# First attention: fp16 halves of the exponentials, turned by DMA transposes in place of TensorE's

## The chip, the cores and the metric

The program runs on the eight cores of one Trainium2 chip. Each core computes all of one batch's first attention, and its own quarter of the tokens later on; the cores don't talk to each other. The metric is the device time of the slowest core in microseconds (us). A core has TensorE (PE in the profile; PEld its weight loads), VectorE (DVE), ScalarE (ACT), GpSimd (POOL) and SyncE (SP), whose queue issues all DMAs here, and 16 DMA engines.

## The reference

Four blocks follow one another, each with a residual and a norm before and after it. The first, which the change touches, is a causal attention with 16 heads of 128 on 2 x 1024 tokens of 256:

```
q = rope(heads(x @ Wq.T + bq)); k = rope(heads(x @ Wk.T + bk)); v = heads(x @ Wv.T + bv)
scores  = einsum('bhqd,bhkd->bhqk', q, k) / sqrt(128)
scores  = where(causal, scores, min)
weights = softmax(scores, axis=-1)
context = einsum('bhqk,bhkd->bhqd', weights, v)
out     = merge(context) @ Wo.T + bo
```

Then come a gated feed-forward block with ternary weights, an attention with 32 small heads, and a second gated feed-forward block.

## The kernel before

Matmuls run on fp16 pairs: each fp32 operand is a high part (a cast) and a low part (the rest), and a product is three matmuls, hi x hi, hi x lo, lo x hi. `attention_0` is one block of hand-written instruction lists, one per engine, which meet through semaphores. The 16 heads (units `u`) follow one another; a head has eight steps `p`, one for each row of 128 queries. `ORDER` takes the rows long, short, long, short: they have 8, 1, 7, 2, 6, 3, 5 and 4 blocks of 128 keys (`BLOCKS`). A row's way: TensorE makes the scores (`score`, L637 on) into PSUM, banks 0 and 1 for even rows and bank 2 for odd ones; VectorE takes the negative maximum (`maximum`, L980); ScalarE the exponential into SBUF, as fp32 in `prob`, with the row's sum in an accumulator that a second instruction reads (`exponent`, L831); TensorE transposes it block by block in fp32 into PSUM banks 3 and 4 (`turn`, L655); ScalarE copies the high part to `pt_hi` (`turned_hi`, L825); VectorE subtracts it from PSUM to get the low part `pt_lo` (`turned_lo`, L974), at most 512 columns at a time, 12 such pairs a head; TensorE multiplies both with the values (`context`, L673).

Every engine's list is by step. TensorE's step `p`: transposes of row `p+1`, scores of row `p+3`, other work, context of row `p`. ScalarE's: high parts of `p+1`, other work, exponential of `p+3`, more other work. VectorE's: low parts of `p+1`, maximum of `p+3`, other work. The other work belongs to later heads. `proj` makes queries and keys of a head in four pieces; ScalarE's `linear` (L792) takes one out of PSUM, two DMAs of SyncE's queue (`swap`, L560 and L561) exchange its halves over the partitions, VectorE's `cosine` (L938) and two POOL instructions (L529, L533) turn it, ScalarE's `rope_hi` (L800) and POOL's `rope_low` (L540) split it. `vals`, `vals_hi` (L807) and `vals_lo` (L944) make the values, `weight_hi` (L813) and `weight_lo` (L928) split the weights, `context_hi` (L838), `context_lo` (L985), `out` (L633) and `add_out` (L958) project the context and add it to `y`. At `p == 5` VectorE also has a piece of the next block's weights: its magnitudes in heads 1 to 6 (L1151), its quantising in heads 8 to 13 (L1173, L1175).

## Time and profile before

| | us |
|---|---|
| median of 3 runs (lowest, highest) | 706.39 (704.96, 715.17) |
| span of the profiled execution, slowest core | 703.9 |
| spans of the eight cores | 694.7 to 703.9 |
| PE busy | 632.8 (90%) |
| DVE busy | 552.4 (78%) |
| ACT busy | 414.2 (59%) |
| POOL busy | 322.9 (46%) |
| DMA, mean over the span | 52 GB/s |

The span of the profiled execution, from its first to its last instruction, is all that the page gives of its own time; it stands 2.5 us under the median. Busy time is time in which an engine had an instruction under way; consecutive instructions of one engine overlap a little, so a stretch can be full although each has a fill of its own. Times without another unit are us from the span's start; a mean in ns is that of one instruction. The first attention takes up the span to about 480 us.

### The profile page before, as it was taken

How to read it: one execution, taken by the hardware profiler on the slowest of the kernel's cores; microseconds unless marked ns; L12 is line 12 of the kernel's file. 1: busy time of each engine (PE TensorE's matmuls, PEld its weight loads, DVE VectorE, ACT ScalarE, POOL GpSimd, SP SyncE). 2: the span in 40 equal slices, each digit the busy share in tenths (PEclk: the TensorE clock that was granted, in tenths of full speed). 3: DMA queues.
4: the chain of work that ended last, by engine and by line, in shares of the span. 5: the costliest groups of instructions: out<-in, count | busy, mean ns of one | idle time of the engine just before them, and what ended most of it. 6: DMA issues, size and time to landing. Idle time of an engine off the chain costs nothing. (4 is left out here: it accounts for less than half of the span.)

```text
span 703.9 us, 15575 instructions; the slowest of 8 cores (694.7 to 703.9 us)
## 1 busy us (share of the span) xinstructions
PE 632.8 (90%) x5988; PEld 460.6 (65%) x5988; DVE 552.4 (78%) x1125; ACT 414.2 (59%) x882; POOL 322.9 (46%) x269
## 2 busy tenths in 40 slices
PE   6689999999999999999999999887898677499796
PEld 6457877877877877777777677675466533244285
DVE  5777888888888878988988988677868878877246
ACT  4476676676666667666766676553744425165532
POOL 1364645645635735655556356104924499400010
PEclk9999999999999999999999999999999869699999
DMA  8831231221221220321312212002200230000000
GB/s 255 240 88 32 53 72 34 64 68 32 68 68 32 69 68 20 80 54 32 75 32 61 46 30 47 2 1 73 46 1 9 66 122 2 0 3 0 1 1 16
DMA packets 24091, 36.32 MB, mean 52 GB/s; under 512 B 6033, under 2 KB 12242, under 8 KB 24018
## 3 DMA queue, kind: packets, MB, share of 16 engines
q1 hardware_dynamic: 24018, 35.33, 20.1%
q8 instruction: 48, 0.79, 0.5%
q14 instruction: 25, 0.20, 0.1%
HBM read 18.00 MB, written 0.26 MB: 26 GB/s over the span
## 5 line engine op out<-in xcount | busy, mean ns | idle before, releaser
L529 POOL TENSOR_TENSOR a_swp<-a_swp,a_sin 128x512 f32<-128x512 f32 x60 | 77.9, 1298 | 60.6 <-DMA a_swp<-a_lin 60.6
L980 DVE TENSOR_REDUCE a_nmax<-psum 128x1 f32<-128x1024 f32 (+7 forms) x128 | 95.4, 746 | 3.2 <-PE psum L646 3.2
L831 ACT ACTIVATE a_prob_big<-psum,a_nmax 128x1024 f32<-128x1024 f32 (+1 forms) x64 | 61.0, 954 | 59.8 <-DVE a_nmax L980 58.1
L533 POOL TENSOR_TENSOR a_rope<-a_swp,a_cosd 128x512 f32<-128x512 f32 x60 | 79.1, 1318 | 4.7
L974 DVE TENSOR_TENSOR a_pt_lo_big<-psum,a_pt_hi_big 128x512 f16<-128x512 f32 (+3 forms) x128 | 69.2, 581 | 12.0 <-ACT a_pt_hi_big L825 12.0
L673 PE MATMUL psum<-a_pt_hi_big,a_v_hi 128*128 128x128 f16 x416 | 73.0, 219 | 1.4 <-issue 1.0
L673 PE MATMUL psum<-a_pt_lo_big,a_v_hi 128*128 128x128 f16 x416 | 73.0, 219 | 0.0
L673 PE MATMUL psum<-a_pt_hi_big,a_v_lo 128*128 128x128 f16 x416 | 73.0, 219 | 0.0
L1974 ACT ACTIVATE a_prob<-psum 128x1024 f32<-128x1024 f32 (+3 forms) x64 | 39.2, 652 | 52.4 <-PE psum L1933 36.3
L645 PE MATMUL psum<-a_k_hi,a_q_hi 128*128 128x384 f16 (+1 forms) x192 | 63.3, 329 | 6.0 <-POOL a_q_lo L540 6.0
L540 POOL TENSOR_TENSOR a_q_lo<-a_rope,a_q_hi 128x512 f16<-128x512 f32 x30 | 34.9, 1162 | 71.2 <-ACT a_q_hi L800 71.2
L540 POOL TENSOR_TENSOR a_k_lo<-a_rope,a_k_hi 128x512 f16<-128x512 f32 x32 | 37.8, 1180 | 56.6 <-ACT a_k_hi L800 56.6
L645 PE MATMUL psum<-a_k_lo,a_q_hi 128*128 128x384 f16 (+1 forms) x192 | 63.1, 329 | 0.0
L2009 DVE TENSOR_REDUCE a_mx<-psum 128x1 f32<-128x512 f32 (+3 forms) x96 | 47.8, 551 | 19.3 <-PE psum L1912 14.1
L655 PE MATMUL psum<-ident,a_prob_big 128*128 128x128 f32 x416 | 59.1, 276 | 4.0 <-DVE a_pt_lo_small L974 3.8
L645 PE MATMUL psum<-a_k_hi,a_q_lo 128*128 128x384 f16 (+1 forms) x192 | 62.3, 329 | 0.0
L831 ACT ACTIVATE a_prob_small<-psum,a_nmax 128x128 f32<-128x128 f32 (+1 forms) x64 | 33.9, 530 | 43.8 <-DVE a_nmax L980 43.7
L825 ACT ACTIVATE a_pt_hi_big<-psum 128x512 f16<-128x512 f32 (+3 forms) x128 | 59.2, 522 | 0.2
L792 ACT ACTIVATE a_lin<-psum,a_head_bias 128x512 f32<-128x512 f32 x62 | 42.6, 689 | 16.9 <-PE psum L608 16.5
L655 PEld LDWEIGHTS psum<-ident,a_prob_big 128*128 128x128 f32 x416 | 45.9, 141 | 9.8 <-DVE a_pt_lo_small L974 5.9
L938 DVE SCALAR_TENSOR_TENSOR a_cosd<-psum,a_head_bias,a_cos 128x512 f32<-128x512 f32 x62 | 46.3, 749 | 6.3 <-ACT a_lin L792 6.3
L958 DVE SCALAR_TENSOR_TENSOR y<-psum,a_rsum,y 128x256 f32<-128x256 f32 x120 | 50.4, 469 | 0.0
(302 smaller groups left out, 1960.4 us busy)
## 6 DMA issues: line engine op xcount, KB each, us to landing
a_swp<-a_lin SPq DMA_DIRECT2D x124, 128.0 KB, 2.3
a_w_raw<-in_L_attn_Wqkv_dram SPq DMA_DIRECT2D x16, 384.0 KB, 3.5
a_wo_raw<-in_L_attn_Wo_dram SPq DMA_DIRECT2D x1, 2048.0 KB
f_raw<-in_L_ffn_w_dram SPq DMA_DIRECT2D x2, 704.0 KB, 6.0
x<-in_x_dram SPq DMA_DIRECT2D x2, 512.0 KB, 5.3
a_rope_tab<-in_rope_dram SPq DMA_DIRECT2D x1, 1024.0 KB, 9.9
f_raw<-in_L_ffn_w_gate_dram SPq DMA_DIRECT2D x1, 1024.0 KB, 5.0
f_raw<-in_L_ffn_w_up_dram SPq DMA_DIRECT2D x1, 1024.0 KB, 7.2
```

What stands on the lines that cost most here:

```text
L529: eng.tensor_tensor(swapped_rows, swapped_rows, sin[:, ch * BANK:(ch + 1) * BANK], ALU.mult).then_inc(sin_done, 1)
L533: eng.tensor_tensor(turned_rows, swapped_rows, times_cos, ALU.add).then_inc(rope_ready, 1)
L540: eng.tensor_tensor(lo[j][:, b, tok], turning(v, i)[3], hi[j][:, b, tok], ALU.subtract).then_inc(qk_ready, 1)
L645: last = pe.matmul(scores(p, a, e), qq[:, b, rows], kk[:, b, a:e], start=(m == 0), stop=(m == 2 and e < n))
L655: last = pe.transpose(c.psum[:, turned_bank(at), (j - j0) * P:(j - j0 + 1) * P], prob[p % 2][:, (p // 2) % 2, j * P:(j + 1) * P], c.ident[ ...
L673: last = pe.matmul(dst, vv[:, b, j, :], pp[p % 2][:, (p // 2) % 2, cols], start=(j == 0 and m == 0), stop=(j == BLOCKS[p] - 1 and m == 2))
L825: act.activation(pt_hi[p % 2][:, (p // 2) % 2, j0 * P:j1 * P], c.psum[:, turned_bank(at), 0:(j1 - j0) * P], ACT.Copy).then_inc(pt_hi_done, 1)
L831: act.activation(prob[p % 2][:, (p // 2) % 2, 0:BLOCKS[p] * P], scores_row(p), ACT.Exp, bias=nmax[:, b, p:p + 1], accum_out=rowsum[:, b, p ...
L958: last = dve.scalar_tensor_tensor(out=yt, in0=work(out_slot(u, i), t * D, (t + 1) * D), scalar=rsum[:, b, p:p + 1], in1=const_y[:, :] if u ...
L974: dve.tensor_tensor(pt_lo[p % 2][:, (p // 2) % 2, cols], c.psum[:, turned_bank(at), 0:(j1 - j0) * P], pt_hi[p % 2][:, (p // 2) % 2, cols], ...
L980: dve.tensor_reduce(nmax[:, b, p:p + 1], scores_row(p), AX.X, ALU.max, negate=True).then_inc(max_done, 1)
L2009: last = dve.tensor_reduce(mx[:, g % 2, a // BANK, t:t + 1], work(("S", g, i))[:, col:col + e - a], AX.X, ALU.max)
```

## The change

The exponential is written back over its scores in PSUM (`exponent`). ScalarE then copies the row to SBUF as fp16 (`split_hi`), VectorE subtracts that from PSUM (`split_lo`), both with the queries on the partitions and a whole row in one instruction, eight pairs a head. The two halves lie side by side in `halves`, and one DMA transpose per row, from SyncE's queue (`turn`, now in the sync block), puts both into `pt`, which holds a whole head, 72 blocks. `context` reads them there. TensorE's transposes and their PSUM banks fall away; the scores of rows 0 and 4 go to banks 0 and 1, those of rows 2 and 6 to banks 3 and 4, the odd ones to bank 2. Scores, maximum, exponential and high split are done four steps ahead (`AHEAD`) instead of three, the low split and the DMA three steps ahead. The preparation of later heads moves by about one step: `proj(u+2, 0)`, `(u+2, 1)` and `(u+2, 2)` go from steps 4, 5, 6 to 3, 4, 5, the fourth piece from step 0 of the next head to step 7, `vals` from 2 and 3 to 1 and 2, `out` from 6, 7, 1 to 5, 6, 0 and 1. New waits: a score waits for the low split of the row whose banks it takes, a high split for the DMA of the row four before, a DMA for the low split and for the context of the same row of the head before. A row's score banks thus stay taken until its low split is done.

```diff
+    AHEAD = 4
-        prob = [sb("prob_big", [P, 2, S]), sb("prob_small", [P, 2, BANK])]
...
+        halves = [sb("halves_big", [P, 2, 2 * S], F16), sb("halves_small", [P, 2, 2 * BANK], F16)]
+        pt = sb("pt", [P, 2 * sum(BLOCKS), P], F16)
...
             if p % 2 == 0:
-                return c.psum[:, a // BANK, a % BANK:a % BANK + b - a]
+                return c.psum[:, 3 * (p // 2 % 2) + a // BANK, a % BANK:a % BANK + b - a]
...
+                def turn(u, p):
+
+                    n = TB * u + p
+                    sp.wait_ge(split_lo_done, n + 1)
+                    wait(sp, ctx_made, n - TB + 1)
+                    both = halves[p % 2][:, p // 2 % 2, 0:2 * BLOCKS[p] * P]
+                    sp.dma_start_transpose(pt[:, BLOCKS_AT[p]:BLOCKS_AT[p] + 2 * BLOCKS[p], :], both).then_inc(turned[n % 4], 16)
...
                 for u in range(NU):
...
+                    for p in range(TB):
+                        v, q = later(u, p, AHEAD - 1)
+                        if exists(v):
+                            turn(v, q)
+                        if p in (3, 4, 5, 7) and exists(u + 2):
+                            swap(u + 2, (3, 4, 5, 7).index(p))
+                        if p == 4 and exists(u + 4):
+                            load_head(sp, u + 4)
...
+                    wait(pe, split_lo_done, TB * u + p - scores_left(p))
...
-                        for j in range(j0, j1):
-                            last = pe.transpose(c.psum[:, turned_bank(at), (j - j0) * P:(j - j0 + 1) * P],
-                                                prob[p % 2][:, (p // 2) % 2, j * P:(j + 1) * P], c.ident[:, :])
...
+                    n = TB * u + p
+                    pe.wait_ge(turned[n % 4], 16 * (n // 4 + 1))
...
+                def split_hi(u, p):
+
+                    n = TB * u + p
+                    act.wait_ge(exp_done, n + 1)
+                    if n >= 4:
+                        act.wait_ge(turned[n % 4], 16 * (n // 4))
+                    act.activation(split(p, 0), scores_row(p), ACT.Copy).then_inc(split_hi_done, 1)
...
-                    act.activation(prob[p % 2][:, (p // 2) % 2, 0:BLOCKS[p] * P], scores_row(p), ACT.Exp,
+                    act.activation(scores_row(p), scores_row(p), ACT.Exp,
                                    bias=nmax[:, b, p:p + 1], accum_out=rowsum[:, b, p:p + 1]).then_inc(exp_done, 1)
...
+                def split_lo(u, p):
+
+                    dve.wait_ge(split_hi_done, TB * u + p + 1)
+                    dve.tensor_tensor(split(p, 1), scores_row(p), split(p, 0), ALU.subtract).then_inc(split_lo_done, 1)
```

`scores_left(p)` is 3 for even rows and 1 for odd ones. In the rows below, names lose their number (`a0_swp` is `a_swp`), and what stands behind "waits" are semaphores. First VectorE, two steps of head 1 (`p` = 4 and 5), before:

```order
L974 TENSOR_TENSOR a_pt_lo_small<-psum,a_pt_hi_small 128x384 [waits a0_pt_hi_done]
L980 TENSOR_REDUCE a_nmax<-psum 128x1 [waits a0_scored]
L928 SCALAR_TENSOR_TENSOR a_w_lo<-a_w_raw,a_w_hi 128x256 [waits a0_whi_ready]
L938 SCALAR_TENSOR_TENSOR a_cosd<-psum,a_head_bias,a_cos 128x512 [waits a0_rope_ready,a0_bias_ready,a0_lin_ready]
L974 TENSOR_TENSOR a_pt_lo_big<-psum,a_pt_hi_big 128x512 [waits a0_pt_hi_done]
L974 TENSOR_TENSOR a_pt_lo_big<-psum,a_pt_hi_big 128x128 [waits a0_pt_hi_done]
L980 TENSOR_REDUCE a_nmax<-psum 128x1 [waits a0_scored]
L938 SCALAR_TENSOR_TENSOR a_cosd<-psum,a_head_bias,a_cos 128x512 [waits a0_rope_ready,a0_bias_ready,a0_lin_ready]
L1151 TENSOR_REDUCE q_mag<-f_raw 128x1
L974 TENSOR_TENSOR a_pt_lo_small<-psum,a_pt_hi_small 128x512 [waits a0_pt_hi_done]
```

and of the changed kernel, the same steps:

```order
L995 TENSOR_TENSOR a_halves_small<-psum,a_halves_small 128x512 [waits a0_split_hi_done]
L1000 TENSOR_REDUCE a_nmax<-psum 128x1 [waits a0_scored]
L951 SCALAR_TENSOR_TENSOR a_w_lo<-a_w_raw,a_w_hi 128x256 [waits a0_whi_ready]
L961 SCALAR_TENSOR_TENSOR a_cosd<-psum,a_head_bias,a_cos 128x512 [waits a0_rope_ready,a0_bias_ready,a0_lin_ready]
L995 TENSOR_TENSOR a_halves_big<-psum,a_halves_big 128x1024 [waits a0_split_hi_done]
L1000 TENSOR_REDUCE a_nmax<-psum 128x1 [waits a0_scored]
L981 SCALAR_TENSOR_TENSOR y<-psum,a_rsum,y 128x256 [waits a0_rsum_ready,a0_out_made]
L981 SCALAR_TENSOR_TENSOR y<-psum,a_rsum,y 128x256
L961 SCALAR_TENSOR_TENSOR a_cosd<-psum,a_head_bias,a_cos 128x512 [waits a0_rope_ready,a0_bias_ready,a0_lin_ready]
L1173 TENSOR_REDUCE q_mag<-f_raw 128x1
L995 TENSOR_TENSOR a_halves_small<-psum,a_halves_small 128x128 [waits a0_split_hi_done]
```

Before, the low part and the maximum of a step are those of rows two apart, and the low part waits for the high part of what TensorE turned. Now the low part of a row stands right behind the work that follows its maximum, and ahead of the next row's maximum. Next ScalarE, from `p` = 4 of the same head, before:

```order
L831 ACTIVATE a_prob_small,a_rowsum<-psum,a_nmax 128x512 [waits a0_max_done]
L825 ACTIVATE a_pt_hi_big<-psum 128x512 [waits a0_ctx_made,a0_turned]
L825 ACTIVATE a_pt_hi_big<-psum 128x128 [waits a0_turned]
L792 ACTIVATE a_lin<-psum,a_head_bias 128x512 [waits a0_swapped1,a0_bias_ready,a0_proj_made]
L831 ACTIVATE a_prob_big,a_rowsum<-psum,a_nmax 128x1024 [waits a0_max_done]
L825 ACTIVATE a_pt_hi_small<-psum 128x512 [waits a0_ctx_made,a0_turned]
L831 ACTIVATE a_prob_small,a_rowsum<-psum,a_nmax 128x128 [waits a0_max_done]
L792 ACTIVATE a_lin<-psum,a_head_bias 128x512 [waits a0_swapped0,a0_bias_ready,a0_proj_made]
L825 ACTIVATE a_pt_hi_big<-psum 128x512 [waits a0_ctx_made,a0_turned]
```

and now:

```order
L851 ACTIVATE psum,a_rowsum<-psum,a_nmax 128x512 [waits a0_max_done]
L846 ACTIVATE a_halves_small<-psum 128x512 [waits a0_turned3,a0_exp_done]
L834 ACTIVATE a_w_hi<-a_w_raw 128x256 [waits a0_w_loaded0]
L813 ACTIVATE a_lin<-psum,a_head_bias 128x512 [waits a0_swapped1,a0_bias_ready,a0_proj_made]
L851 ACTIVATE psum,a_rowsum<-psum,a_nmax 128x1024 [waits a0_max_done]
L846 ACTIVATE a_halves_big<-psum 128x1024 [waits a0_turned0,a0_exp_done]
L851 ACTIVATE psum,a_rowsum<-psum,a_nmax 128x128 [waits a0_max_done]
L846 ACTIVATE a_halves_small<-psum 128x128 [waits a0_turned1,a0_exp_done]
L813 ACTIVATE a_lin<-psum,a_head_bias 128x512 [waits a0_swapped0,a0_bias_ready,a0_proj_made]
L851 ACTIVATE psum,a_rowsum<-psum,a_nmax 128x896 [waits a0_max_done]
L821 ACTIVATE a_k_hi<-a_rope 128x512 [waits a0_scored,a0_rope_ready]
```

The high part moved from the start of a step to its end, behind the exponential of the same row; `linear(u+2, 2)`, the last `a_lin` row but one, stands behind a split. Last SyncE's queue, from the first row of a head on, before:

```order
L489 DMA a_w_raw<-in_L_attn_Wqkv_dram 128x768 [waits a0_wlo_ready]
L560 DMA a_swp<-a_lin 64x512 [waits a0_rope_ready,a0_lin_ready]
L561 DMA a_swp<-a_lin 64x512
L560 DMA a_swp<-a_lin 64x512 [waits a0_rope_ready,a0_lin_ready]
L561 DMA a_swp<-a_lin 64x512
L560 DMA a_swp<-a_lin 64x512 [waits a0_rope_ready,a0_lin_ready]
```

and now:

```order
L578 DMA_TRANSPOSE a_pt<-a_halves_big 128x16x128 [waits a0_ctx_made,a0_split_lo_done]
L569 DMA a_swp<-a_lin 64x512 [waits a0_rope_ready,a0_lin_ready]
L570 DMA a_swp<-a_lin 64x512
L578 DMA_TRANSPOSE a_pt<-a_halves_small 128x2x128 [waits a0_ctx_made,a0_split_lo_done]
L578 DMA_TRANSPOSE a_pt<-a_halves_big 128x14x128 [waits a0_ctx_made,a0_split_lo_done]
L569 DMA a_swp<-a_lin 64x512 [waits a0_rope_ready,a0_lin_ready]
L570 DMA a_swp<-a_lin 64x512
L578 DMA_TRANSPOSE a_pt<-a_halves_small 128x4x128 [waits a0_ctx_made,a0_split_lo_done]
L578 DMA_TRANSPOSE a_pt<-a_halves_big 128x12x128 [waits a0_ctx_made,a0_split_lo_done]
L578 DMA_TRANSPOSE a_pt<-a_halves_small 128x6x128 [waits a0_ctx_made,a0_split_lo_done]
```

The swaps (`a_swp`) and the weight load keep their order among themselves; eight transposes a head, of 16, 2, 14, 4, 12, 6, 10 and 8 blocks, stand between them.

## Rows read from the trace of the kernel before

**Rows 1.** Windows: span; PE, PEld, DVE, ACT, POOL busy (count); granted clock, DMA share, GB/s

```profile
69.04:257.10 188.06, 188.06 (x1989) 147.16 (x1987) 159.32 (x293) 130.92 (x303) 102.95 (x85) 1.00 0.24 56
284.88:397.50 112.62, 110.63 (x1150) 84.65 (x1148) 98.30 (x173) 74.94 (x175) 60.71 (x49) 1.00 0.24 54
```

**Rows 2.** TensorE timeline: start us, us, line and form, from 205.2 us

```profile
205.27 1.04 PE L655 MATMUL psum<-ident,a_prob_big 128*128 128x128 f32 x8
206.14 0.38 PE L645 MATMUL psum<-a_k_hi,a_q_hi 128*128 128x512 f16 x1
```

**Rows 3.** Groups by form, VectorE, 122.76 to 230.24 us: xcount | busy us, mean ns | idle

```profile
L974 DVE TENSOR_TENSOR a_pt_lo_big<-psum,a_pt_hi_big 128x512 f16<-128x512 f32 x20 | 13.3, 682 | 1.4 <-ACT a_pt_hi_big L825 1.4
L938 DVE SCALAR_TENSOR_TENSOR a_cosd<-psum,a_head_bias,a_cos 128x512 f32<-128x512 f32 x16 | 12.0, 749 | 1.9 <-ACT a_lin L792 1.9
...
L944 DVE SCALAR_TENSOR_TENSOR a_v_lo<-psum,a_v_hi 128x512 f16<-128x512 f32 x8 | 5.5, 691 | 7.9 <-ACT a_v_hi L807 7.9
...
L980 DVE TENSOR_REDUCE a_nmax<-psum 128x1 f32<-128x1024 f32 x4 | 4.9, 1213 | 0.0
L1151 DVE TENSOR_REDUCE q_mag<-f_raw 128x1 f32<-128x768 f32 x5 | 4.7, 942 | 0.0
...
L980 DVE TENSOR_REDUCE a_nmax<-psum 128x1 f32<-128x128 f32 x4 | 1.1, 280 | 0.0
L974 DVE TENSOR_TENSOR a_pt_lo_big<-psum,a_pt_hi_big 128x128 f16<-128x128 f32 x4 | 1.1, 280 | 0.0
```

**Rows 4.** Groups by form, ScalarE, the same stretch

```profile
L825 ACT ACTIVATE a_pt_hi_big<-psum 128x512 f16<-128x512 f32 x20 | 11.5, 599 | 0.0
...
L831 ACT ACTIVATE a_prob_big<-psum,a_nmax 128x1024 f32<-128x1024 f32 x5 | 5.6, 1114 | 0.6
...
L831 ACT ACTIVATE a_prob_small<-psum,a_nmax 128x128 f32<-128x128 f32 x4 | 1.5, 369 | 3.8 <-DVE a_nmax L980 3.8
L825 ACT ACTIVATE a_pt_hi_big<-psum 128x128 f16<-128x128 f32 x4 | 1.1, 278 | 0.0
```

**Rows 5.** VectorE timeline from 201 us

```profile
201.06 1.22 DVE L980 TENSOR_REDUCE a_nmax<-psum 128x1 f32<-128x1024 f32 x1
202.23 0.75 DVE L938 SCALAR_TENSOR_TENSOR a_cosd<-psum,a_head_bias,a_cos 128x512 f32<-128x512 f32 x1
```

**Rows 6.** ScalarE timeline, 201 to 212 us

```profile
201.51 0.69 ACT L792 ACTIVATE a_lin<-psum,a_head_bias 128x512 f32<-128x512 f32 x1 [1.12 <-PE psum L608]
202.31 1.12 ACT L831 ACTIVATE a_prob_big<-psum,a_nmax 128x1024 f32<-128x1024 f32 x1
203.32 0.19 ACT L831 ACTIVATION_READ_ACCUMULATOR a_prob_big<-psum,a_nmax 128x1 f32 x1
...
210.33 0.63 ACT L800 ACTIVATE a_k_hi<-a_rope 128x512 f16<-128x512 f32 x1
210.85 0.28 ACT L825 ACTIVATE a_pt_hi_small<-psum 128x128 f16<-128x128 f32 x1
```

**Rows 7.** Groups by form, VectorE, 284.88 to 369.29 us

```profile
L1173 DVE TENSOR_SCALAR below<-f_raw,q_neg 128x768 f16<-128x768 f32 x4 | 5.7, 1426 | 0.0
...
L1175 DVE SCALAR_TENSOR_TENSOR ternary<-f_raw,q_pos,below 128x768 f16<-128x768 f32 x3 | 3.9, 1313 | 0.1
```

**Rows 8.** Timeline of SyncE's queue: start us, us of issue

```profile
6.43 9.52 SPq L502 DMA_DIRECT2D a_bias_v<-in_L_attn_bv_dram  x1
16.00 4.30 SPq L503 DMA_DIRECT2D a_bias_o<-in_L_attn_bo_dram  x1
...
203.37 0.58 SPq L489 DMA_DIRECT2D a_w_raw<-in_L_attn_Wqkv_dram  x1
...
225.51 0.46 SPq L560 DMA_DIRECT2D a_swp<-a_lin  x1
226.01 0.60 SPq L561 DMA_DIRECT2D a_swp<-a_lin  x1
```

**Rows 9.** DMA issues of the page: xcount, KB each, us to landing

```profile
a_swp<-a_lin SPq DMA_DIRECT2D x124, 128.0 KB, 2.3
```

More of the change, by code:

```diff
@@ L396, in attention_0 @@
     BLOCKS = [t + 1 for t in ORDER]
-    CHUNKS_AT = [sum(-(-n // STRIPS) for n in BLOCKS[:p]) for p in range(TB)]
-    NC = sum(-(-n // STRIPS) for n in BLOCKS)
+    AHEAD = 4
+    BLOCKS_AT = [2 * sum(BLOCKS[:p]) for p in range(TB)]
     SPLIT_AT = {1: 1, 0: 2, 2: 3}
@@ L462, in scores_row, with scores_left, split, turned_block @@
             if p % 2 == 0:
-                return c.psum[:, 0:2, :].rearrange("p b n -> p (b n)")[:, 0:BLOCKS[p] * P]
+                at = 3 * (p // 2 % 2)
+                return c.psum[:, at:at + 2, :].rearrange("p b n -> p (b n)")[:, 0:BLOCKS[p] * P]
             return c.psum[:, 2, 0:BLOCKS[p] * P]
-        def chunks(p):
-            n = BLOCKS[p]
-            return [(CHUNKS_AT[p] + i, j0, min(n, j0 + 4)) for i, j0 in enumerate(range(0, n, 4))]
-        def turned_bank(at):
-            return 3 + at % 2
+        def scores_left(p):
+            return 3 if p % 2 == 0 else 1
+        def split(p, part):
+            n = BLOCKS[p] * P
+            return halves[p % 2][:, p // 2 % 2, part * n:(part + 1) * n]
+        def turned_block(p, part, j):
+            return pt[:, BLOCKS_AT[p] + part * BLOCKS[p] + j, :]
+        def later(u, p, steps):
+            return divmod(TB * u + p + steps, TB)
         const_bank = c.psum[:, 5, D:2 * D]
@@ L667, in context @@
                     dst = c.psum[:, 5, (p % 4) * P:(p % 4 + 1) * P]
[L668 to L674 removed]
+                    n = TB * u + p
+                    pe.wait_ge(turned[n % 4], 16 * (n // 4 + 1))
+                    for j in range(BLOCKS[p]):
+                        for m, (vv, part) in enumerate(((v_hi, 0), (v_lo, 0), (v_hi, 1))):
+                            last = pe.matmul(dst, vv[:, b, j, :], turned_block(p, part, j),
+                                             start=(j == 0 and m == 0), stop=(j == BLOCKS[p] - 1 and m == 2))
                     last.then_inc(ctx_made, 1)
@@ L1082, in _ @@
                 cosine(1, 2)
-                turned_lo(0, 0, 0)
+                split_lo(0, 0)
                 maximum(0, 0, 2)
+                split_lo(0, 1)
                 out_weight_lo(1)
+                cosine(1, 3)
+                maximum(0, 0, 3)
+                split_lo(0, 2)
                 for u in range(NU):
```

215 lines of the change are left out of this document (98 added, 117 removed).

## The prediction

> **What bounds the kernel now.** I read the busy time of each engine over stretches first, then TensorE's timeline, then the waits, and last VectorE (DVE) and ScalarE (ACT) row by row. The stretch from 69 to 257 us is seven heads long: TensorE is busy through all of it, at a granted clock of 1.00, which is 2.4 GHz; VectorE has work for 159.32 of 188.06 us, ScalarE for 130.92 [rows 1]. So a head takes 188.06 / 7 = 26.87 us and TensorE sets that. In the four heads from 284.88 us VectorE also quantises weights, and a head takes 112.62 / 4 = 28.15 us with TensorE idle for 0.5 us of each and VectorE busy for 24.6 [rows 1]. What makes TensorE shorter therefore counts in full only until VectorE, or a chain that runs through it, takes over.
>
> **What the change removes.** Eight fp32 transposes stand between starts at 205.27 and 206.14 us [rows 2]: 0.87 / 8 = 0.109 us each. A head has 36, so TensorE is left with 26.87 - 3.92 = 22.95 us. VectorE subtracts in 8 instructions instead of 12. Its subtractions cost 0.280 us at 128 columns and 0.682 at 512 [rows 3], so 0.134 per block of 128 and 0.146 apart from columns; four fewer give back 0.6 us, from 159.32 / 7 = 22.8 to 22.2 us. If nothing else counted, a head would take about 23.
>
> **What it adds: a loop.** Before, VectorE's subtraction at step p belongs to row p+1, whose exponential was done two steps earlier, and TensorE's transposes stand between. After, step p on VectorE is: subtraction of row p+3, maximum of row p+4; and ScalarE does, in the same step, the exponential of p+4, then what `rope_hi` and `vals_hi` have, then the high split of p+4. The next step's subtraction waits for that split, and the next maximum stands behind the subtraction. So maximum, exponential, high split, subtraction, next maximum are one closed chain, eight links a head, whatever TensorE does. (Issuing rows four steps ahead doesn't open it: both queues hold the links next to each other.)
>
> Its price, all from rows of before. A link with B blocks: maximum 0.280 + 0.133 (B-1) [rows 3], subtraction 0.280 + 0.134 (B-1) [rows 3], exponential 0.369 + 0.106 (B-1), copy of the high part 0.278 + 0.107 (B-1) [rows 4]. Over the eight rows (36 blocks): 5.96 + 5.99 + 5.92 + 5.22 = 23.1 us. Joints: on VectorE the next instruction starts 0.05 to 0.07 us before the recorded end (201.06 + 1.22 against 202.23) [rows 5], and ScalarE starts 0.03 after VectorE's end (202.28 to 202.31) [rows 5, 6]. The split has to wait for the read of the accumulator, which ends at 203.51, 0.08 after the exponential [rows 6]. A link without work in between thus has +0.10, one with it -0.03: three and five, +0.15 in sum. Work in between: four `rope_hi` and two `vals_hi`, each about 0.52 from start to start (210.33 to 210.85) [rows 6], 3.1 us. Where VectorE's own work in a step outlasts ScalarE's: at p = 5 `cosine` waits for `linear(2)`, which now stands behind the split (0.6 + 0.7 = 1.3 us more, from the 0.69 of `linear` [rows 6] and the 0.749 of `cosine` [rows 3], each less its overlap); and at p = 1 the low part of the values, 0.691 [rows 3] and started when `vals_hi` ends, outlasts the split beside it, 0.49 for its three blocks, by about 0.25. Sum: 23.1 + 0.15 + 3.1 + 1.3 + 0.25 = 27.9 us a head. I take that nothing else of ScalarE (`weight_hi`, `linear`, `context_hi`) is in the chain, since it lies beside the subtraction and the maximum, 1.2 to 1.9 us a step.
>
> In six heads a magnitude of 0.94 us [rows 3] comes at p = 5, 0.87 after overlap: 28.7. In six others the quantising, 1.43 + 1.31 [rows 7] less overlap, 2.6: 30.5.
>
> **The DMA part.** A head turns 72 blocks of 128x128 fp16, 2.36 MB, in eight transfers from SyncE's queue, between the eight swap transfers (0.46 to 0.60 us of issue each) and the weight load (0.58) [rows 8]. No row of before shows such a transfer. Low end: the DMA engines move 56 GB/s while 0.24 busy [rows 1], so 233 GB/s: 10.1 us a head. High end: a load in 2,048 separate pieces held the queue 9.52 us and the next one 4.30 [rows 8]; a head's transposes have 72 x 128 = 9,216 block rows, so up to 4.5 x 9.52 = 42.8 us a head. I take the low end, as the nearest row is the swap, also from SBUF to SBUF, 128 KB landed in 2.3 us [rows 9]. Then the cover is ample: a subtraction comes one step after its score, the context three steps later, 3 x 3.5 = 10.5 us, against some 5 for issue, 512 KB and landing. Swaps queue behind a transpose, 2 us at worst, and POOL, busy 102.95 of 188.06 us [rows 1], has that to spare. If the cover is gone, TensorE's context waits, then ScalarE's split, which needs the transfer of four rows before.
>
> The exponential now writes PSUM, which no row shows. Bounds from rows: half of its 0.26 us apart from columns gone, -0.13 x 8 = -1 us a head; or a second pass over its columns as costly as the copy, +5.2 [rows 4]. I take no change.
>
> The Trainium skill (ScalarE: Activation LUTs, Step-by-step: what each stage is for) says ScalarE reaches PSUM faster than SBUF. By that rule the sum would move toward the bound of -1 us a head, 721 us in all; no row of this trace shows it.
>
> **Sum.** Against 26.87: six heads at 28.7, +11.0; one at 27.9, +1. Against 28.15: six at 30.5, +14.1. The first head gets 3 us for a start in which splits, issue (0.6) and landing (2.3) replace the first transposes, and 1 for its loop; the last two give 1. Together +31 us: 703.9 + 31 = 735 for the profiled execution. The runs' median is 2.5 us above its span, so 737. At 2.4 GHz nothing changes; TensorE is still busy 4/5 of a head.
>
> **The rivals.** (a) The forecast: loop-bound, transposes hidden, 721 to 750: chance 0.53.
>
> (b) Within 2%: the same loop, each link 0.1 to 0.2 us shorter because of PSUM: up to 1.6 us a head, 710 to 720. For it: the joints are my weakest rows. Chance 0.15.
>
> (c) Faster, the change doing what the count of TensorE says: TensorE at 22.95 and, in quantising heads, VectorE at 24.6 - 0.6 = 24.0; 9 x 3.9 + 6 x 4.1 = 60 less, some 5 more for start and friction, 737 - 31 - 60 + 5 = 651 us. It decides only if the loop is under 23 us, that is if the splits of one row could overlap the next maximum. The orders on both queues speak against it: 0.05.
>
> (d) Slower by far, the transposes not hidden: it decides once the queue is full, at (27.9 - 5.0) / 72 = 0.32 us a block, 5.0 being eight swap transfers and the load. At the high end above, 42.8 + 5.0 = 47.8 us a head, 737 + 16 x 19.9 = 1,055 us. For it: one block may be cut into more pieces than I know; against it: 233 GB/s for large rows. Chance 0.20.
>
> The Trainium skill (VectorE: DVE Perf Modes, The three transpose paths) gives 1,309 ns for a 128x128 block of 2-byte values through the DMA crossbar and prefers TensorE where the result may lie in PSUM. Were blocks moved one after the other at that figure, a head would take 94 us by an estimate and the kernel about 1,800; with blocks overlapping, the same page fits (a).
>
> (e) The exponential slower into PSUM: to +5.2 us a head, 750 to 820: 0.07.
>
> **How the numbers follow.** About 2% (14 us) is what a measurement of this kernel tells from no change. Faster: (c), 0.05. Same: (b), 0.15. Slower: (a), (d), (e), 0.80. The range has to reach into (b) and (d): from 708, where only (c), 0.05, is left out, to 850, which keeps (e) and the near quarter of (d) and leaves out 0.15. For (a) alone it is 721 to 750.
>
> **What would show it.** Right: no transposes on TensorE, which is busy some 80% in the stretch of the heads; VectorE idle ahead of the new subtraction with ScalarE's split as releaser, about 5 us a head; ScalarE waiting for the maximum; a head of 27.9 to 28.7 us, 30.5 when quantising; TensorE's waits released by VectorE or ScalarE. (d) would show as context matmuls released by a DMA, with SyncE's queue full; (b) or (e) in the mean of the exponential at 1,024 columns, now 1,114 ns [rows 4]; (c) in TensorE busy through as before. I would be most wrong if a transposing transfer costs more than 0.32 us a block.

## The result, and the profile after

The changed kernel takes 750.96 us (median of four runs, 744.44 to 751.22) against 706.15 before: a ratio of 1.060, interval 1.054 to 1.065. It is slower, as forecast; 737 was predicted, 708 to 850 as the range, 721 to 750 for the likeliest case alone, which the result passes by 1 us. Medians in us, here and below, include slower executions, in which the cores of one die show a lower granted clock; the ratios and their intervals leave these out. The profiled execution has a span of 749.2 us (core 5) against 703.9, so 45.3 us more.

The page, busy time by engine and TensorE in forty equal slices:

```profile
PE 598.1 (80%) x5412; PEld 410.5 (55%) x5412; DVE 546.6 (73%) x1061; ACT 414.1 (55%) x818; POOL 319.8 (43%) x269
...
PE   7578879888788788887877977786788859399886
```

TensorE is busy less than before: while the heads run (to slice 28), two slices reach 90%. The windows of the heads (six that take magnitudes, then six that quantise; columns as in [rows 1]):

```profile
98.25:276.07 177.82, 147.97 (x1492) 105.50 (x1489) 135.22 (x229) 112.06 (x235) 87.77 (x72) 0.97 0.76 130
305.66:489.84 184.18, 146.05 (x1471) 104.43 (x1469) 140.50 (x233) 109.78 (x230) 87.69 (x72) 0.97 0.63 120
```

Six heads take 177.82 us, 29.64 each, where one took 26.87 before; six quantising heads take 184.18, 30.70 each (before 27.92, by the starts of the maximum of 1,024 columns at 282.52 and 450.03). TensorE is busy 0.83 of the first stretch, VectorE 0.76 and ScalarE 0.63: no engine is full. The DMA engines went from a share of 0.24 at 56 GB/s [rows 1] to 0.76 at 130. The waits (engine, its tile and line <- the releaser: us in total, times, longest):

```profile
ACT psum L851 <- DVE a_nmax L1000: 177.8, 126, 4.6
POOL a_swp L538 <- DMA a_swp<-a_lin: 105.2, 28, 7.1
...
DVE a_halves_big L995 <- ACT a_halves_big L846: 59.7, 44, 2.3
...
PE psum L696 <- issue: 24.5, 14, 2.0
PE psum L679 <- POOL a_q_lo L549: 23.0, 11, 8.1
```

ScalarE's exponential waits for VectorE's maximum, and VectorE's subtraction for ScalarE's high split: each waits for the other, 126 and 44 times. The 24.5 us put down to "issue" are 14 waits ahead of the context of a head's first row; each ends 0.10 us after VectorE's `context_lo` (as at 201.12, after a `context_lo` from 200.34 to 201.02), which that context waits for by the kernel. The step at p = 2 of one head shows how. VectorE first, then ScalarE, then GpSimd (POOL):

```profile
208.67 0.55 DVE L995 TENSOR_TENSOR a_halves_small<-psum,a_halves_small 128x384 f16<-128x384 f32 x1
209.13 0.81 DVE L1000 TENSOR_REDUCE a_nmax<-psum 128x1 f32<-128x640 f32 x1
211.38 0.69 DVE L967 SCALAR_TENSOR_TENSOR a_v_lo<-psum,a_v_hi 128x512 f16<-128x512 f32 x1 [1.44 <-ACT a_v_hi L828]
211.99 1.39 DVE L951 SCALAR_TENSOR_TENSOR a_w_lo<-a_w_raw,a_w_hi 128x256 f16<-128x256 f32 x1
213.31 0.81 DVE L995 TENSOR_TENSOR a_halves_big<-psum,a_halves_big 128x640 f16<-128x640 f32 x1
```

```profile
209.98 0.77 ACT L851 ACTIVATE psum<-psum,a_nmax 128x640 f32<-128x640 f32 x1 [1.27 <-DVE a_nmax L1000]
...
210.76 0.59 ACT L828 ACTIVATE a_v_hi<-psum 128x512 f16<-128x512 f32 x1
211.24 0.63 ACT L821 ACTIVATE a_q_hi<-a_rope 128x512 f16<-128x512 f32 x1
211.76 0.70 ACT L846 ACTIVATE a_halves_big<-psum 128x640 f16<-128x640 f32 x1
```

```profile
211.95 1.15 POOL L549 TENSOR_TENSOR a_q_lo<-a_rope,a_q_hi 128x512 f16<-128x512 f32 x1 [0.94 <-ACT a_q_hi L821]
```

The maximum of five blocks ends at 209.94, the exponential starts at 209.98; the split ends at 212.46, but the subtraction starts at 213.31, since `vals_lo`, and a `weight_lo` that takes 1.39 us and ends at 213.38, stand ahead of it. In the groups by form, 128.06 to 246.59 us, answering to [rows 3, 4], ScalarE and then VectorE:

```profile
L851 ACT ACTIVATE psum<-psum,a_nmax 128x1024 f32<-128x1024 f32 x4 | 4.4, 1088 | 4.0 <-DVE a_nmax L1000 4.0
L846 ACT ACTIVATE a_halves_big<-psum 128x1024 f16<-128x1024 f32 x4 | 4.1, 1024 | 0.1
...
L851 ACT ACTIVATE psum<-psum,a_nmax 128x128 f32<-128x128 f32 x4 | 1.4, 342 | 6.0 <-DVE a_nmax L1000 6.0
```

```profile
L951 DVE SCALAR_TENSOR_TENSOR a_w_lo<-a_w_raw,a_w_hi 128x256 f16<-128x256 f32 x12 | 8.9, 741 | 0.0
...
L995 DVE TENSOR_TENSOR a_halves_big<-psum,a_halves_big 128x1024 f16<-128x1024 f32 x4 | 4.9, 1225 | 5.3 <-ACT a_halves_big L846 5.3
...
L995 DVE TENSOR_TENSOR a_halves_small<-psum,a_halves_small 128x128 f16<-128x128 f32 x4 | 1.1, 280 | 0.0
```

The exponential of 1,024 columns into PSUM takes 1,088 ns, 26 less than the 1,114 into SBUF [rows 4]; that of 128 columns 342 against 369. The Trainium skill (ScalarE: Activation LUTs, Step-by-step: what each stage is for) says that ScalarE reaches PSUM faster than SBUF, and the trace agrees, by 26 and 27 ns. The split and the subtraction of 128 columns, 278 and 280 ns, are what a copy and a subtraction cost before.

The transposes, from the DMA issues (xcount, KB each, us to landing) and the timeline of SyncE's queue (start us, us of issue):

```profile
a_swp<-a_lin SPq DMA_DIRECT2D x124, 128.0 KB, 2.7
...
a_pt<-a_halves_big SPq DMA_TRANSPOSE x64, 4.0
a_pt<-a_halves_small SPq DMA_TRANSPOSE x64, 3.3
```

```profile
200.12 1.56 SPq L578 DMA_TRANSPOSE a_pt<-a_halves_big  x1
...
203.56 2.81 SPq L578 DMA_TRANSPOSE a_pt<-a_halves_small  x1
...
209.24 1.20 SPq L578 DMA_TRANSPOSE a_pt<-a_halves_small  x1
```

A transfer holds the queue 1.2 to 1.7 us, by the medians of seven of the eight rows, and 2.99 (up to 3.70) for the row of eight blocks, whose issue is the next one after the weight load in most heads. It lands 3.3 or 4.0 us after issue (medians of the small and the big rows). The DMA engines are busy 0.76 x 29.64 = 22.5 us a head against 0.24 x 26.87 = 6.4 before, so the 72 blocks hold them for 16.1 us, 0.22 us a block.

### The profile page after: what moved, and what is told of

Same layout as the page of the kernel before. It is cut to its first block and busy times, and to the rows that moved or that the text cites. A ratio compares the mean times of both kernels' runs of the same rounds, so it can differ in the third digit from the quotient of the medians.

```text
span 749.2 us, 14433 instructions; the slowest of 8 cores (736.8 to 749.2 us)
## 1 busy us (share of the span) xinstructions
PE 598.1 (80%) x5412; PEld 410.5 (55%) x5412; DVE 546.6 (73%) x1061; ACT 414.1 (55%) x818; POOL 319.8 (43%) x269
## 5 line engine op out<-in xcount | busy, mean ns | idle before, releaser
L851 ACT ACTIVATE psum<-psum,a_nmax 128x1024 f32<-128x1024 f32 (+7 forms) x128 | 91.5, 715 | 178.0 <-DVE a_nmax L1000 177.8
L696 PE MATMUL psum<-a_pt,a_v_hi 128*128 128x128 f16 x1152 | 125.2, 227 | 30.6 <-issue 24.5
L538 POOL TENSOR_TENSOR a_swp<-a_swp,a_sin 128x512 f32<-128x512 f32 x60 | 77.0, 1283 | 147.1 <-DMA a_swp<-a_lin 105.2
L696 PEld LDWEIGHTS psum<-a_pt,a_v_hi 128*128 128x128 f16 x1152 | 98.5, 102 | 40.6 <-issue 31.4
L696 PE MATMUL psum<-a_pt,a_v_lo 128*128 128x128 f16 x576 | 109.8, 227 | 0.0
L995 DVE TENSOR_TENSOR a_halves_big<-psum,a_halves_big 128x1024 f16<-128x1024 f32 (+1 forms) x64 | 65.3, 1021 | 59.7 <-ACT a_halves_big L846 59.7
L696 PEld LDWEIGHTS psum<-a_pt,a_v_lo 128*128 128x128 f16 x576 | 58.8, 102 | 5.9 <-issue 0.6
L641 PE MATMUL psum<-xT_hi,a_w_hi 128*128 128x512 f16 x128 | 49.4, 386 | 8.0 <-DVE a_cosd L961 7.8
L846 ACT ACTIVATE a_halves_big<-psum 128x1024 f16<-128x1024 f32 (+1 forms) x64 | 54.9, 858 | 0.6
L666 PE MATMUL psum<-a_wo_hi,a_ctx_hi 128*128 128x256 f16 x128 | 38.0, 297 | 16.3 <-DVE y L981 13.4
L641 PE MATMUL psum<-xT_hi,a_w_lo 128*128 128x512 f16 x128 | 49.5, 386 | 0.0
```

The costliest lines, as they stand in the source:

```text
L538: eng.tensor_tensor(swapped_rows, swapped_rows, sin[:, ch * BANK:(ch + 1) * BANK], ALU.mult).then_inc(sin_done, 1)
L641: last = pe.matmul(projected(v, i), a[:, v % 2, j, k, :], m[:, k, tok], start=(n == 0), stop=(n == 3 * KT - 1))
L696: last = pe.matmul(dst, vv[:, b, j, :], turned_block(p, part, j), start=(j == 0 and m == 0), stop=(j == BLOCKS[p] - 1 and m == 2))
L846: act.activation(split(p, 0), scores_row(p), ACT.Copy).then_inc(split_hi_done, 1)
L851: act.activation(scores_row(p), scores_row(p), ACT.Exp, bias=nmax[:, b, p:p + 1], accum_out=rowsum[:, b, p:p + 1]).then_inc(exp_done, 1)
L995: dve.tensor_tensor(split(p, 1), scores_row(p), split(p, 0), ALU.subtract).then_inc(split_lo_done, 1)
```

## The experiments

The theory (1) is the forecast's: maximum, exponential, high split and subtraction form a closed loop through two queues, and only what stands in it counts. Its rivals are the DMA transposes and their queue (2), and POOL with what VectorE loses beside it (3). The heads below are means between starts of the 1,024-column maximum, over the same six magnitude and six quantising heads.

| version | us | ratio to before, interval | head, magnitudes | head, quantising |
|---|---|---|---|---|
| before | 706.15 | 1 | 26.87 | 27.92 |
| changed | 750.96 | 1.060 (1.054 to 1.065) | 29.64 | 30.70 |
| half the subtraction | 713.54 | 1.013 (1.008 to 1.018) | 27.09 | 28.81 |
| half the transposes | 750.35 | 1.061 (1.055 to 1.067) | 29.62 | 30.42 |
| half as many transposes again | 785.60 | 1.111 (1.104 to 1.117) | 32.59 | 32.27 |
| `rope_hi` behind the split | 727.58 | 1.029 (1.021 to 1.037) | 28.03 | 29.38 |
| `weight_lo` first | 735.61 | 1.044 (1.036 to 1.052) | 28.84 | 30.33 |
| `cosine` late | 740.97 | 1.047 (1.041 to 1.054) | 28.10 | 30.52 |
| loop cleared: those three | 718.46 | 1.015 (1.011 to 1.020) | 26.54 | 29.51 |
| cleared, quantising at p = 4 | 698.66 | 0.991 (0.988 to 0.994) | 25.81 | 26.86 |
| loop open | 723.44 | 1.027 (1.022 to 1.032) | 27.40 | 30.63 |
| open, `weight_lo` first | 714.42 | 1.014 (1.007 to 1.020) | 26.74 | 29.19 |
| open, all moves but `rope_hi` | 677.21 | 0.956 (0.952 to 0.961) | 25.08 | 25.29 |
| before, quantising at p = 4 | 706.89 | 0.998 (0.994 to 1.003) | 26.89 | 27.41 |

**Half the subtraction.**

```diff
-                    dve.tensor_tensor(split(p, 1), scores_row(p), split(p, 0), ALU.subtract)
+                    part = slice(0, BLOCKS[p] * P // 2)
+                    dve.tensor_tensor(split(p, 1)[:, part], scores_row(p)[:, part], split(p, 0)[:, part], ALU.subtract)
```

> VectorE subtracts over the first half of each row's columns only; the low parts of the other half are left at old values, so part of the low products is left out of what is computed. All transfers, splits and matmuls stay as they are. Theory 1 (loop): 18 blocks of columns at 0.134 us less in each head, 2.4 us x 16 = 38 us less: 713 us, less what a set to zero at the start adds (at most 4 us). Theory 2 (DMA transposes) and a bound by TensorE: no change, 745 to 755. VectorE only busy, no loop: also no change as long as it idles 27% of the span.

Measured 713.54, where 713 was worked out. A magnitude head is 2.55 us shorter, a quantising one 1.89; 2.4 were taken from VectorE. In the magnitude heads an engine that is busy 0.76 of the stretch gives back all that is taken from it: a chain through it explains that, and neither the transposes, which were all still there, nor TensorE can set the time.

**Half the transposes, and half as many again.**

```diff
-                    sp.dma_start_transpose(pt[:, BLOCKS_AT[p]:BLOCKS_AT[p] + 2 * BLOCKS[p], :], both)
+                    sp.dma_start_transpose(pt[:, BLOCKS_AT[p]:BLOCKS_AT[p] + BLOCKS[p], :], split(p, 0))
```

> Only the high half of each row is turned (36 blocks of 128x128 a head in place of 72); the product with the low half uses the high half again, so the low parts are left out of what is computed. Issues, splits, subtractions and matmuls keep their number. Theory 1 (loop): the transposes are hidden, so halving them changes nothing: 742 to 753 us, a few us at most from landings that stand in the open at the start and the end. Theory 2 (DMA transposes or their queue set the time): the 15 us a head that they hold of the DMA engines fall to half, 720 us or less. The share of the DMA engines in the heads should go from 0.76 to about 0.5 in either case.

```diff
+                    wait(sp, turned[(n - 2) % 4], 32 * ((n - 2) // 4 + 1))
+                    sp.dma_start_transpose(spare[:, n % 2, 0:BLOCKS[p], :], split(p, 0)).then_inc(turned[n % 4], 16)
                     sp.dma_start_transpose(pt[:, BLOCKS_AT[p]:BLOCKS_AT[p] + 2 * BLOCKS[p], :], both)
```

> In addition to what the changed kernel does, the high half of each row is turned a second time, to a tile that nobody reads, ahead of the transfer that counts, on the same queue: 108 blocks of 128x128 a head, 16 transfers. The context waits for both. Theory 1 (loop, the DMA engines only near their limit): 0.76 of the DMA engines at 29.6 us a head are 22.5 us, about 15 of them for transposes; half as many again makes 30, about the length of a head: 751 to 785 us, with context matmuls beginning to wait for transfers. Theory 2 (DMA transposes already set the time): half as much again of what they cost, 7.5 us or more in each of 16 heads, 870 us. If there were ample room, as the forecast said (10 us a head), 751 unchanged.

The windows of the magnitude heads, of the half and then of the one and a half:

```profile
98.14:275.86 177.72, 147.91 (x1492) 105.68 (x1489) 135.20 (x229) 111.92 (x235) 87.71 (x72) 0.97 0.44 90
```

```profile
102.61:298.14 195.53, 153.07 (x1490) 105.78 (x1488) 138.36 (x230) 114.23 (x234) 89.94 (x72) 0.95 0.85 154
```

With half the blocks the DMA share falls from 0.76 to 0.44 and the head stays at 29.62 us: 750.35 in all. The transposes are hidden. The eight issues a head were still there; half the subtraction, with all issues in place, shows that they don't set the time either, so theory 2 is out for the changed kernel. But the room is small: 36 blocks and eight issues more cost 3 us a head and 35 in all. The waits of that run show where it gives way:

```profile
POOL a_swp L539 <- DMA a_swp<-a_lin: 229.6, 52, 8.8
...
DVE a_cosd L964 <- POOL a_rope L543: 34.9, 15, 3.3
...
PE psum L699 <- DMA a_pt<-a_halves_big: 23.1, 14, 3.5
```

TensorE waits for blocks 23.1 us in total, and the swaps, queued behind transposes, come later: POOL waits 229.6 us for them, 105.2 in the changed kernel, and cosines then wait for POOL. The run adds issues as well as blocks, and has a wait of its own on SyncE's queue, so it doesn't say which of them costs.

**`rope_hi` behind the split**, and **`weight_lo` first.** On ScalarE, shown for one of the four, and on VectorE:

```diff
+                        if exists(v):
+                            split_hi(v, q)
                         if p == 0 and exists(u + 1):
                             rope_hi(u + 1, 1 - b, 2)
...
-                        if exists(v):
-                            split_hi(v, q)
```

> ScalarE issues the four rope_hi of a head behind the high split of their step in place of ahead of it. Nothing else changes. Theory 1 (loop): each rope_hi was a part of the loop, 0.52 us from start to start, four a head, 15 heads: 751 - 31 = 720 us, and where the late rope_hi makes POOL's low part, and so the next head's first score, late by up to 1 us a head, 735. Theory 2 (DMA transposes): no change, 745 to 755. Theory 3 (POOL's rotary chain is what is late): slower, 751 to 765, since each link of it starts later.

```diff
+                        if p == 2 and exists(u + 2):
+                            weight_lo(u + 2, 0)
                         if p == 2 and exists(u + 1):
                             vals_lo(u + 1, 1 - b, 1)
-                        if p == 2 and exists(u + 2):
-                            weight_lo(u + 2, 0)
```

> VectorE does weight_lo(u+2, 0) of p = 2 ahead of vals_lo(u+1, 1) in place of behind it, so that it lies beside the exponential. Theory 1 with the step at p = 2 as the one that was mis-sized: it took 4.64 us where 3.82 was worked out, since a weight_lo of 1.39 us stood in the loop; out of it, 0.8 us less in 14 heads: 751 - 11 = 740 us, and the longest weight_lo gets shorter if POOL's subtraction beside it was what stretched it. If the loop is not what counts, or the copy of the values is late anyway: no change, 748 to 754.

The first gives 23 us of the 31 worked out, 1.6 a magnitude head, of the 2.1 that four `rope_hi` took; theory 3 in its form that a late rotary chain costs time is out. The second gives 15 us (12 by the spans) where 11 were worked out, and 0.80 us a magnitude head. Step p = 2 on VectorE, with `weight_lo` first:

```profile
204.19 0.81 DVE L1000 TENSOR_REDUCE a_nmax<-psum 128x1 f32<-128x640 f32 x1
204.92 0.41 DVE L951 SCALAR_TENSOR_TENSOR a_w_lo<-a_w_raw,a_w_hi 128x256 f16<-128x256 f32 x1
206.45 0.69 DVE L967 SCALAR_TENSOR_TENSOR a_v_lo<-psum,a_v_hi 128x512 f16<-128x512 f32 x1 [1.11 <-ACT a_v_hi L828]
207.56 0.82 DVE L995 TENSOR_TENSOR a_halves_big<-psum,a_halves_big 128x640 f16<-128x640 f32 x1 [0.42 <-ACT a_halves_big L846]
```

It now takes 0.41 us, lies ahead of and beside the exponential, and the subtraction starts 3.37 us after the start of the maximum in place of 4.18. Two things changed at once, its place and its length: at its old place with 0.41 us it would have ended at 211.99 + 0.41 = 212.40, before the split (212.46), by an estimate from the rows of the changed kernel. By that estimate the 0.8 us is what `weight_lo` loses beside POOL (the last section), and in this form theory 3 has a part in the loop.

**`cosine` late**, and the three together, the **loop cleared**:

```diff
-                        if p == 5 and exists(u + 2):
+                        if p == 6 and exists(u + 2):
                             cosine(u + 2, 2)
```

> VectorE does cosine(u+2, 2) at p = 6 behind the maximum, in place of at p = 5, where it waits for linear(u+2, 2) that stands behind ScalarE's split. Nothing else changes. Theory 1 with the forecast's term of 1.3 us for this step: out of the loop at p = 5, where the exponential and the split of one block hide 0.8 us only, and hidden at p = 6 beside those of seven blocks: 15 x 1.3 = 20 us less, 731 us. Any theory in which the loop doesn't set the time: 748 to 754; later cosines would then make the rotary chain late and the time longer.

> The three reorderings together, the loop itself left closed: rope_hi behind the split on ScalarE, weight_lo(u+2, 0) ahead of vals_lo(u+1, 1), cosine(u+2, 2) at p = 6. Theory 1 (loop, each insertion in it costs its own length): the gains add up, 751 - 23 - 15 - 20 = 693 us, 685 to 705, about 2% below the kernel before. Theory 2 or 3 (something else comes up as soon as the loop gets shorter: DMA transposes at 0.8 and more of the DMA engines, or POOL's rotary chain): well above the sum, 705 to 720.

A magnitude head gains 1.54 us, somewhat more than the term of 1.3; a quantising head only 0.18, and so 10 us come in place of 20. VectorE, POOL and TensorE in one quantising head:

```profile
392.10 0.61 DVE L1195 TENSOR_SCALAR below<-f_raw,q_neg 128x768 f16<-128x768 f32 x1
392.74 1.92 DVE L1197 SCALAR_TENSOR_TENSOR ternary<-f_raw,q_pos,below 128x768 f16<-128x768 f32 x1
```

```profile
392.13 1.71 POOL L538 TENSOR_TENSOR a_swp<-a_swp,a_sin 128x512 f32<-128x512 f32 x1 [0.41 <-DMA a_swp<-a_lin]
393.92 1.86 POOL L542 TENSOR_TENSOR a_rope<-a_swp,a_cosd 128x512 f32<-128x512 f32 x1
```

```profile
396.57 0.61 PE L641 MATMUL psum<-xT_hi,a_w_hi 128*128 128x512 f16 x1 [1.10 <-DVE a_cosd L961]
```

Two things stand against the gain. The quantising moved ahead in time, and in all six heads `ternary` takes 1.90 to 1.92 us where each took 1.02 before the move; `below` got shorter, 0.99 us in the mean for 1.18 (0.61 in this head), and here, in one head of the six, POOL's own two take 1.71 and 1.86 in place of 1.27. And the later `cosine` holds back `proj(u+2, 3)`, which stands ahead of a context on TensorE, by 1.10 us in each of the six (0.66 in the magnitude heads); that this lengthens the head was not shown. With the three moves together `ternary` takes 1.90 again, and they give 32 us, not 58: heads of 26.54 us, but 29.51 when quantising. My 693 counted 3.6 us for every head; the magnitude heads give 3.1, less than the 3.95 of the three moves alone, and the quantising ones 1.2, so that 15 of the 25 us missing are theirs.

**Loop open.** VectorE takes the next maximum ahead of the subtraction:

```diff
+                        v, q = later(u, p, AHEAD)
+                        if exists(v) and (u, p) != (TOTAL_IN, 5):
+                            maximum(v, v % 2, q)
                         v, q = later(u, p, AHEAD - 1)
                         if exists(v):
                             split_lo(v, q)
...
-                        v, q = later(u, p, AHEAD)
-                        if exists(v):
-                            maximum(v, v % 2, q)
```

> VectorE takes the maximum of row p+4 ahead of the subtraction of row p+3 (one step, where the scratch values for the magnitudes lie in the same bank, keeps its old order). Nothing is added or left out. Theory 1 (the closed loop of maximum, exponential, high split and subtraction sets the time): the subtraction now lies beside the next exponential, the loop is open, a head goes to what VectorE has to do, some 25 to 27 us in place of 29.6 to 31: 751 - 16 x 3.3 = about 698 us, 685 to 715, and VectorE becomes the busiest beside TensorE. Theory 2 (the DMA transposes or their queue set it): the heads stay at 29 to 31 us, 745 to 755. Theory 3 (POOL's work and what VectorE loses beside it sets it): at most a few us less, 735 to 750.

> The open loop with weight_lo(u+2, 0) ahead of vals_lo(u+1, 1) alone; cosine, magnitudes and quantising stay at p = 5. It splits the 46 us between the open loop (723) and the open loop with all three moves (677). If what stands at p = 5 is the larger part, because it holds up the maximum of seven blocks behind it: 705 to 718. If the weight_lo of 1.4 us is: 685 to 700. In the quantising heads, 31.0 us with the open loop alone, the wait for the copy of the values at p = 2 should fall, and the wait for ctx_hi of 2.1 us stay in the first case.

The open loop gives 28 us of 53. Magnitude heads fall to 27.40, quantising ones stay at 30.63. Its largest wait of TensorE, and VectorE in a quantising head:

```profile
PE psum L679 <- DVE a_halves_small L995: 54.0, 31, 4.4
```

```profile
294.53 0.84 DVE L1198 TENSOR_SCALAR below<-f_raw,q_neg 128x768 f16<-128x768 f32 x1
295.41 1.90 DVE L1200 SCALAR_TENSOR_TENSOR ternary<-f_raw,q_pos,below 128x768 f16<-128x768 f32 x1
297.23 1.08 DVE L1000 TENSOR_REDUCE a_nmax<-psum 128x1 f32<-128x896 f32 x1
...
300.80 1.09 DVE L995 TENSOR_TENSOR a_halves_big<-psum,a_halves_big 128x896 f16<-128x896 f32 x1 [0.85 <-ACT a_halves_big L846]
304.00 0.69 DVE L1005 TENSOR_TENSOR a_ctx_lo<-psum,a_ctx_hi 128x512 f16<-128x512 f32 x1 [2.11 <-ACT a_ctx_hi L858]
```

TensorE's score of an odd row waits for the subtraction of the odd row before, since odd rows have one bank: the loop is open over one step and closed over two. And the quantising (0.84 + 1.90 us) now stands ahead of the maximum of seven blocks at 297.23, what hangs on it comes late, and VectorE then waits 2.11 us for `ctx_hi`, ahead of the next maximum. With `weight_lo` out of the way it takes 714.42: of the 46 us to the best version it is 9, and 37 came with the moves away from p = 5 (10 and 41 by the ratios), the first of the two cases expected. How these divide between `cosine`, and magnitudes and quantising, was not tried, nor what the granted clock has in them: over the quantising heads it was 0.90 in the open loop, 0.92 with `weight_lo` first and 1.00 in the best version. From 290 to 440 us, in the quantising heads, the wait for the copy of the values falls (7.5 to 4.5 us) and that for `ctx_hi` stays (9.5 and 9.8).

**Quantising at p = 4**, in the cleared, the open and the old kernel:

```diff
-                        if p == 5 and TOTAL_IN - len(ternary.pieces) <= u < TOTAL_IN:
+                        if p == 4 and TOTAL_IN - len(ternary.pieces) <= u < TOTAL_IN:
                             ternary.magnitudes(dve, u - TOTAL_IN + len(ternary.pieces))
-                        if p == 5 and TOTAL_IN < u <= TOTAL_IN + len(ternary.pieces):
+                        if p == 4 and TOTAL_IN < u <= TOTAL_IN + len(ternary.pieces):
                             ternary.quantise(dve, u - TOTAL_IN - 1)
```

> The version with the loop cleared (three reorderings), and in addition the magnitudes and the quantising of a head move from p = 5 to p = 4 on VectorE. At p = 5 they stand in the loop (the exponential and split of one block hide 0.8 us, and what stands there takes 1.8 us and more); at p = 4 VectorE idles 1.4 us ahead of the subtraction of 1,024 columns, and POOL is then waiting for a transfer, so that the ternary step should not be stretched to 1.9 us as it was beside POOL. Theory 1 (loop): 13 heads by 1.3 us less than the cleared version's 718: 701 us, 695 to 708, the first that isn't slower than the kernel before. If by now TensorE's waits for cosine and POOL set the heads: 712 to 720.

> The open loop (maximum of row p+4 ahead of the subtraction of row p+3) with weight_lo(u+2, 0) ahead of vals_lo(u+1, 1), cosine(u+2, 2) at p = 6 and magnitudes and quantising at p = 4; rope_hi stays ahead of the split. The open loop alone gave 723, with heads of 27.0 us, but of 31.0 us when quantising, where the maximum at p = 6 stood behind cosine and quantising. Theory 1: weight_lo 0.9 us less in 14 heads and 1.5 us in the quantising ones: 700 us, 690 to 708. Rival: the second loop, score of an odd row, maximum, exponential, split and subtraction of that row, two steps long since the odd rows have one bank, is what sets these heads; then only what stands in that one falls away, 712 to 722.

> The kernel before the change, with magnitudes and quantising moved from p = 5 to p = 4 on VectorE and nothing else. It asks whether what the last two versions won was to be had without the transposes on the DMA queue. In nine heads before, TensorE is busy all through, 26.87 us each, and nothing of VectorE can shorten them; in the six quantising heads of 28.0 us VectorE is in the way by 1.15 us at most, 7 us in all: 700 to 707 us. If the versions with the open loop owed their time to this move alone, it would come near 680.

With the loop closed but cleared, 698.66 us: 20 less than without the move, and 0.9% under the kernel before, though `ternary` was still 1.90 us or more in four heads of six, against what was expected. With the loop open, 677.21 us, 4.4% under it: 23 below the 700 that I had worked out and 13 below the low end of that range, so the estimate of this one was wrong in size. The rival expected there, that the second loop sets these heads (712 to 722), is out. The old kernel gains nothing from the move (0.998): its quantising heads do, 0.5 us each, but TensorE sets the others. So the move alone doesn't make the gain; it comes with the changed way of the rows, once the loop is out of the way. Windows and two waits of the best version:

```profile
92.91:243.40 150.49, 142.20 (x1490) 102.21 (x1489) 135.66 (x230) 113.61 (x235) 89.61 (x72) 1.00 0.85 154
268.60:420.36 151.76, 139.29 (x1484) 101.44 (x1482) 139.15 (x232) 111.57 (x231) 93.67 (x72) 1.00 0.82 146
```

```profile
DVE a_halves_big L995 <- ACT a_halves_big L846: 14.8, 27, 1.1
...
PE psum L679 <- DVE a_halves_small L995: 4.8, 8, 2.0
```

TensorE is busy 142.20 of 150.49 us, 0.94 of it, and VectorE 0.90; the wait for the odd rows' subtraction fell from 54.0 with the open loop alone to 4.8 us, and VectorE's for the split from 59.7 in the changed kernel to 14.8. A head of 25.1 us is 2 above the 22.95 that the forecast counted for TensorE alone.

## Why the prediction came out as it did

- **Direction and mechanism: right.** The closed loop is what sets the time. Half a subtraction less gave 2.55 us a head for 2.4 worked out, and the two waits of the loop named ahead are there: ScalarE for the maximum, and VectorE for the split, 59.7 + 5.0 us over 16 heads, 4.0 a head where about 5 were named. TensorE's waits were to be released by VectorE or ScalarE; 23.0 us of them are POOL's, for `rope_low`.
- **Length of the heads: one term missed.** Magnitude heads took 29.64 us, 28.7 were forecast; quantising ones 30.70, 30.5. Step by step the sum holds but for one: p = 2, where "VectorE's own work in a step outlasts ScalarE's" is not asked of `weight_lo`. It stands behind `vals_lo`, takes 1.39 us and makes the subtraction 0.82 us later than the split does (212.46 to 213.31, less a joint of 0.03). With the 0.41 us that it takes elsewhere it would have ended before the split. Some of it was to be had from the trace before: in that, 27 `weight_lo` without POOL beside them take 0.41 us, and 13 that lie mostly beside POOL 1.31. I had read a mean. Over six heads this and small joints make 5.6 us; the two heads beside them (28.62 and 29.59 us) grew 1.8 and 1.9, where one that grows by 1 was counted.
- **Quantising heads.** Growth over before: 6 x 2.78 = 16.7 us, 14.1 forecast. The 0.82 of p = 2 is in it, but `below` and `ternary` took 1.18 and 1.02 us, not 1.43 and 1.31 [rows 7], and gave some back. The forecast's base was also too long: 28.15 us came from a stretch whose ends lie 2.4 and 3.0 us behind the starts of maxima [rows 1], and from maximum to maximum a quantising head took 27.92, which over six heads is 1.4 of the 2.6 us missing.
- **The end: missed.** "The last two give 1", but from the last head's first maximum to the statistics of the next block's norm it takes 5.9 us more (489.84 to 531.13 against 450.03 to 485.44). VectorE there:

```profile
511.11 0.68 DVE L1000 TENSOR_REDUCE a_nmax<-psum 128x1 f32<-128x512 f32 x1
511.70 0.68 DVE L1005 TENSOR_TENSOR a_ctx_lo<-psum,a_ctx_hi 128x512 f16<-128x512 f32 x1
...
519.01 1.08 DVE L120 BATCH_NORM_STATS2 entry_y_stats<-y 128x6 f32<-128x256 f32 x3
```

The low part of the context at 511.70 stands behind the maximum at 511.11, the last of the loop; from the head's first maximum to it are 21.9 us, 18.2 before (450.03 to 468.27). Seven of the last head's eight links had no term in the sum. Another 1.7 us lie between it and the earlier statistics at 519.01, 7.3 in place of 5.6, and 0.6 behind. Whether the landing of the last transposes makes these was not tried.

- **The start: 2.9 us** (1.05 to the first maximum, 1.85 in head 0), 4 forecast. Together: 31 forecast, 45 measured. Of the 14 us between, the magnitude heads are 5.6, the two beside them 2.6, the quantising heads 2.6 and the end 4.9, less 1.1 at the start and 0.4 behind the first attention; p = 2 is in the heads with some 11 (14 by 0.82), and the shorter quantising took some of it back.
- **The transposes: right that they are hidden, wrong in size.** The low end, 10.1 us a head, was taken; they hold the DMA engines 16.1 us. That is 0.22 us a block, under the 0.32 from which rival (d) decides, and half the blocks changed nothing. The Trainium skill (VectorE: DVE Perf Modes, The three transpose paths) gives 1,309 ns a block; in this case's transfers, with 2 to 16 blocks each, a block takes 0.22 us of the engines' time, and the reading that led to 1,800 us is refuted. "Swaps queue behind a transpose, 2 us at worst" was too low: a transpose holds the queue 1.56 us (big rows, median) and up to 3.70, and POOL waits up to 7.1 us for a swap. In the changed kernel it had that to spare.
- **Rival (b)**, shorter links through PSUM: the exponential is 26 ns shorter, 0.2 us a head, not 1.6. **(e)** is refuted by the same row, although the result, 750.96 us, lies in the range that (e) had. **(c)** asked for an order in which splits overlap the next maximum; the orders spoke against it, and the open loop with what it needed around it gives 677, where (c) had 651.
- **"At 2.4 GHz nothing changes": nearly.** The granted clock was 0.97 in both stretches, 1.00 before; what that costs was not measured.

## What to carry to other kernels

When a change makes two engines pass one row back and forth, write the loop out, queue by queue, and ask of every instruction in either queue whether it lies beside the partner's work or ends after it; an instruction in the loop costs its full length although both engines idle a quarter of the time or more. Work that can move goes where its engine waits longest, but look at what then lies beside it: `ternary` went from 1.02 to 1.90 us by a move. Read durations by what lies beside them, not as a mean, and when a loop is opened over one step look for the one over two steps, through a single buffer.
